# Order of the second K projection and the output projections in each head of a multi-head attention kernel

**Profiler page.** The page is one execution under the profiler, slowest core; times in us unless marked ns, Lnnn a source line. Parts: engine busy times, 40 slices in busy tenths (PEclk is TensorE's granted clock), DMA queues, the critical chain, the costliest instruction groups (busy, mean ns, idle before and its releaser), DMA issues.

```text
span 287.3 us, 5266 instructions; the slowest of 8 cores (286.2 to 287.3 us)
## 1 busy us (share of the span) xinstructions
PE 280.4 (98%) x1770; PEld 254.1 (88%) x1770; DVE 217.2 (76%) x447; ACT 186.3 (65%) x363; POOL 186.5 (65%) x155
## 2 busy tenths in 40 slices
PE   7899999999999999999999999999999999999995
PEld 7778888888989898989989898989898999899995
DVE  5778698787877778786877787777878686576874
ACT  1557597768696866667667657676665756684452
POOL 3603858574829097897969696979799795481200
PEclk9999999999999999999999999999999999999999
DMA  6951646757566454535576353547352514300002
GB/s 145 248 166 38 182 113 154 173 119 223 143 181 164 120 128 109 132 103 135 123 178 177 82 144 100 123 106 214 98 136 63 136 46 105 81 0 3 0 2 73
DMA packets 19690, 34.23 MB, mean 119 GB/s; under 512 B 4624, under 2 KB 6672, under 8 KB 19664
## 3 DMA queue, kind: packets, MB, share of 16 engines
q1 hardware_dynamic: 19136, 32.79, 44.7%
q0 software_dynamic: 384, 0.98, 1.4%
q10 hardware_dynamic: 144, 0.13, 0.1%
HBM read 13.70 MB, written 0.52 MB: 50 GB/s over the span
## 4 chain that ended last, share of the span: by engine, by line
PE 88%; DVE 3%; ACT 2%; DMA 2%; POOL 2%; issue 1%; SPq 0%; DVEq 0%; POOLq 0%; ACTq 0%
PE pj L804 41%; PE scores L804 18%; PE z_bank L939 17%; PE scores L970 4%; DMA raw_qkv<-wqkv 2%; PE pj L980 2%; PE pj L815 2%; PE scores L907 1%; PE z_bank L924 1%; ACT probsT_hi L645 1%; DVE probs L748 1%; PE pj L892 1%; DVE scores L739 1%; POOL probsT_lo L552 1%; PE scores L834 1%
## 5 line engine op out<-in xcount | busy, mean ns | idle before, releaser
L552 POOL TENSOR_TENSOR probsT_lo<-arena,probsT_hi 128x1024 fp32r<-128x1024 f32 (+3 forms) x60 | 92.3, 1569 | 53.1 <-ACT probsT_hi L645 53.1
L634 ACT ACTIVATE probs<-scores,neg_max 128x256 f32<-128x256 f32 (+3 forms) x60 | 47.8, 796 | 29.0 <-DVE neg_max L739 28.9
L739 DVE CUSTOM_DVE_ANT_0 scores<-scores,hidden_keys 128x256 f32<-128x256 f32 (+1 forms) x64 | 52.6, 824 | 14.0 <-PE scores L804 14.0
L748 DVE STREAM_TRANSPOSE probs<-probs 128x256 f32<-128x256 f32 (+3 forms) x60 | 50.5, 842 | 12.5 <-ACT probs L634 12.4
L645 ACT ACTIVATE probsT_hi<-arena 128x1024 fp32r<-128x1024 f32 (+3 forms) x60 | 42.4, 734 | 0.0
L620 ACT ACTIVATE v_hi<-pj 128x512 fp32r<-128x512 f32 x32 | 19.1, 598 | 29.1 <-PE pj L804 27.1
L804 PE MATMUL pj<-xT_hi,w_qk_hi 128*128 128x512 f32 x90 | 35.4, 393 | 0.0
L804 PE MATMUL pj<-xT_lo,w_qk_hi 128*128 128x512 f32 x90 | 35.4, 393 | 0.0
L939 PE MATMUL z_bank<-probsT_hi,v_hi 128*128 128x64 f32 (+3 forms) x112 | 35.1, 314 | 0.2 <-POOL probsT_lo L552 0.2
L939 PE MATMUL z_bank<-probsT_lo,v_hi 128*128 128x64 f32 (+3 forms) x112 | 35.2, 314 | 0.0
L939 PE MATMUL z_bank<-probsT_hi,v_lo 128*128 128x64 f32 (+3 forms) x112 | 35.2, 314 | 0.0
(11 more groups left out here) (124 smaller groups left out, 700.9 us busy)
## 6 DMA issues: line engine op xcount, KB each, us to landing
arena<-probs SPq DMA_DIRECT2D x228, 80.0 KB, 2.1
raw_qkv<-wqkv SPq DMA_DIRECT2D x24, 256.0 KB, 3.5
raw_ff<-w SPq DMA_DIRECT2D x3, 704.0 KB, 5.7
raw_o<-wo SPq DMA_DIRECT2D x8, 256.0 KB, 3.0
raw_ff<-w SPq DMA_DIRECT2D x2, 640.0 KB, 6.2
arena<-xk SPq DMA_DIRECT2D x4, 256.0 KB, 4.6
arena<-probs POOLq DMA_DIRECT2D x12, 80.0 KB, 2.9
stream<-xq SPq DMA_DIRECT2D x1, 512.0 KB, 7.0
```

The costliest lines, as they stand in the source:

```text
L552: gp.tensor_tensor(turned_probs("lo", r), cells_of(turned[h % 2], r), turned_probs("hi", r).bitcast(f32), ALU.subtract).then_inc(pl_done, 1)
L634: sc.activation(cells_of(probs[h % 2][:, :], i), by_cell(src), ACT.Exp, bias=neg_max[:, h, i:i + 1], scale=-1.0, accum_out=row).then_inc(s ...
L739: ve.tensor_tensor_reduce(out=tile, in0=tile, in1=hidden_keys[:, S - keys_of(i):], scale=1.0, scalar=LARGEST, op0=ALU.add, op1=ALU.min, ac ...
L748: ve.transpose(own, own).then_inc(tr_done, 1)
```

**Starting point.**

| | us |
|---|---|
| three measured times | 288.9, 305.5, 305.59 |
| median of them | 305.5 |
| profiled execution, its own time | 289.06 |
| profiled execution, span of the slowest core | 287.3 |
| spans of the eight cores in it | 286.2 to 287.3 |
| TensorE busy | 280.4 (98%) |
| VectorE busy | 217.2 (76%) |
| ScalarE busy | 186.3 (65%) |
| GpSimd busy | 186.5 (65%) |

**Reference program.**

```python
def _L0_attn_ref(x, W_K, W_Q, W_V, W_O):          # x 4x1024x256, 16 heads of 128
    k = jnp.einsum('ihd,bpd->biph', W_K, x)
    q = jnp.einsum('ihd,bpd->biph', W_Q, x)
    v = jnp.einsum('ihd,bpd->biph', W_V, x)
    scores = jnp.einsum('biph,biqh->biqp', k, q)
    mask = jnp.tril(jnp.ones((pos, pos), dtype=x.dtype))
    masked = scores * mask - jnp.float32(10000000000.0) * (1.0 - mask)
    attn = jax.nn.softmax(masked / jnp.sqrt(jnp.float32(d_head)), axis=-1)
    z = jnp.einsum('biqp,biph->biqh', attn, v)
    z_flat = jnp.transpose(z, (0, 2, 1, 3)).reshape(b, pos, -1)
    return jnp.einsum('df,bqf->bqd', W_O, z_flat)

x = x + _L0_attn_ref(_layernorm(x), W_K, W_Q, W_V, W_O)
x = x + _L0_ffn_ref(_layernorm(x), w1, w2, w3)    # gated, ternary weights, 704 hidden units
```

**Modification.** In the list of each engine the step `("QK", 1, 2)` moves: on TensorE and VectorE from between the two `O` steps to ahead of both; on ScalarE, which has no `O` steps, from behind the third `PH` step to ahead of it. The shared ring of banks follows the order of the lists. No instruction is added, taken out or changed in size.

```diff
 PE_HEAD = [
     ("S", 0, 0), ("S", 0, 1), ("AV", -2, 0), ("AV", -2, 1), ("S", 0, 2), ("S", 0, 3), ("AV", -2, 2), ("AV", -2, 3), ("V", 0, 0),
-    ("QK", 1, 0), ("QK", 1, 1), ("O", -2, 0), ("QK", 1, 2), ("O", -2, 1), ("V", 0, 1),
+    ("QK", 1, 0), ("QK", 1, 1), ("QK", 1, 2), ("O", -2, 0), ("O", -2, 1), ("V", 0, 1),
 ]
 ACT_HEAD = [
     ("S", 0, 0), ("S", 0, 1), ("W", 0, 4), ("W", 0, 5), ("S", 0, 2), ("S", 0, 3), ("AE", -2, 0), ("V", 0, 0), ("QK", 1, 0),
-    ("PH", -1, 0), ("QK", 1, 1), ("PH", -1, 1), ("PH", -1, 2), ("QK", 1, 2), ("V", 0, 1), ("PH", -1, 3),
+    ("PH", -1, 0), ("QK", 1, 1), ("PH", -1, 1), ("QK", 1, 2), ("PH", -1, 2), ("V", 0, 1), ("PH", -1, 3),
 ]
 DVE_HEAD = [
     ("S", 0, 0), ("V", -1, 1), ("S", 0, 1), ("TR", 0, 0), ("TR", 0, 1), ("S", 0, 2), ("S", 0, 3), ("TR", 0, 2), ("TR", 0, 3),
-    ("AE", -2, 0), ("V", 0, 0), ("R", 0, 0), ("QK", 1, 0), ("QK", 1, 1), ("O", -2, 0), ("QK", 1, 2), ("O", -2, 1),
+    ("AE", -2, 0), ("V", 0, 0), ("R", 0, 0), ("QK", 1, 0), ("QK", 1, 1), ("QK", 1, 2), ("O", -2, 0), ("O", -2, 1),
 ]
```

**Effect.** Run time went up by 1.1%.

| | before | after |
|---|---|---|
| median of the six measured times, us | 305.54 | 308.12 |
| lowest, us | 288.87 | 291.95 |
| profiled execution, its own time | 289.06 | 291.95 |
| span of its slowest core | 287.3 | 290.1 |

The ratio of after to before is 1.0109, 95% interval 1.0065 to 1.0152: slower by about 1.1%, or 3.1 us, and within 2%.

What follows compares the result with a forecast made beforehand. TensorE, busy all 15.54 us of a middle head's 15.54 us period, was taken to bound the kernel. A standstill of 12 x 0.4 = 4.8 us on 288.9 us gave 293.7 us, 1.7% slower; the range was 0.15 to 0.6 us a head.

Steps and rivals of the forecast that it cites:

- TensorE sets the time and no work changes: In a middle head TensorE is busy all 15.54 us of the period; the change removes no work, so gains nothing.
- The lateness of the bank: At V 1 in each head: QK 2's bank comes free at 164.69, 0.16 us behind V 1's due start of 164.53.
- The slack before: In the ring of three banks before the change, the slack was claimed to be half a microsecond or more.
- The standstill that follows from the lateness: At V 1, whose weight load waits too: with signal and load, TensorE stands still an estimated 0.4 us a head.
- Twelve times the same: V 1 follows the moved steps in 12 heads, so the loss sums to 12 x 0.4 = 4.8 us.
- The base of the sum: For the whole kernel, the loss was added to 288.9 us, the lowest measured time, which the profiled execution matches.

**Why the prediction was right about the cause and wrong in its size.**

**The main cause.** The change made the kernel 3.1 us slower, because V 1, the second step on V in a head, now follows QK 2, the second K projection, in a ring of three PSUM banks, and QK 2's bank is released after V 1 is due. TensorE stands still for it for 0.30 us in all but one of the 12 heads that have a V 1, and the period of a head went from 15.54 to 15.82 us. With the new order kept and only the first output projection moved to a bank outside the ring, the kernel took 288.68 us, a ratio of 0.9996 to the kernel before (0.9986 to 1.0005); with the same move of bank in the old order it took 289.0 us. That is the whole loss within what these runs can tell apart.

**TensorE sets the time and no work changes: held.** The same 5266 instructions run at the same clock, so only a hole could move the time.

**The lateness of the bank: held, to 0.01 us.** The forecast said that the bank would come free 0.16 us behind V 1's due start, by adding ScalarE's start 0.26 us behind the slot of QK 2, VectorE's 0.63 us later, and its 0.69 us. In the kernel after, these read 0.26 (133.10 against 132.84), 0.63 and 0.69, and the end at 134.42 is 0.15 us behind the 134.27 at which V 1 was due. The first of these had little room: ScalarE's step ahead of it is drawn from 132.30 to 133.15, past the 133.10 at which the hi part starts, where the forecast had counted it as over. That this hand-off decides was shown apart: with ScalarE's list put back as it was and TensorE's and VectorE's in the new order, ScalarE's hi part of QK 2 comes 0.46 us later, the head takes 0.45 us more, and the kernel 298.15 us.

**The slack before: overstated.** The forecast had half a microsecond or more. V 1's bank was then that of O 0, the first output projection, which VectorE released at 164.15, 0.38 us ahead of V 1's start at 164.53. Nothing in the sum used it.

**The standstill that follows from the lateness: mis-sized, the step that failed.** The forecast put 0.24 us on top of the 0.16 for the signal and the weight load, 0.4 us in a head. The head became 0.28 us longer. In the new order without the wait (the first output projection in the other bank) it takes 15.52 us, so the standstill itself is 15.82 - 15.52 = 0.30 us, of which the order gives back 0.02: 0.15 of lateness and 0.15 on top, not 0.24. The rows show why. The load starts 0.05 us behind the release (134.47 against 134.42) and lasts 0.19, but its whole length is not paid: in the stream a load starts 0.12 us ahead of its matmul (134.58 and 134.70), so the extra is about 0.05 + 0.12 us and not 0.05 + 0.19. The Trainium skill, TensorE: Matmul & The Clock Gate, section Architectural detail: the array is 16× 32×32, not 1× 128×128, says that a matmul may begin before its weight load has completed. The trace agrees as far as its drawn lengths go: the load of 134.58 is drawn to 134.77, and its matmul starts at 134.70.

**Twelve times the same: nearly.** One of the 12 heads lost only 0.06 us. It holds two small matmuls for the feed-forward part, ahead of the output projections in the new order, which already make that head 15.76 us long before the change; V 1 is due later there and the bank is almost in time. Another head, the first of the twelve, went from 16.10 to 16.44 us; up to 0.06 us of these 0.34 come with the order alone, as with the first output projection in the other bank this head takes 16.16 us. So the sum over the heads is 0.34 + 10 x 0.28 + 0.06 = 3.2 us. The stretches ahead of these heads and behind them are 0.1 and 0.15 us shorter in the profile after, which gives the 2.9 us between the two profiled executions (289.06 and 291.95); the cores of one execution differ by up to 0.9 us ahead of the loop, so these two are no effect of the change that can be told apart. The lowest measured times differ by 3.1 us. The forecast had 12 x 0.4 = 4.8.

**The base of the sum: wrong for the median.** The forecast added its 4.8 us to 288.9 us, the lowest of the three times before, and gave 293.7 us; 0.15 to 0.6 us a head make a range of about 290.7 to 296.1. The median of those three times was 305.5, and the median after is 308.12 us, outside that range. The median before plus the change, 305.5 + 3.1 = 308.6, would have been near it. From the lowest times, 288.87 before and 291.95 after, the change is 3.1 us, and 291.95 lies inside the range, 1.75 us below the forecast.

**What the busy share hides.** TensorE is shown 98% busy in both kernels, and in the head after 15.77 of 15.82 us, though it stands still for 0.30 us: the first matmul behind the hole is drawn 0.39 us long instead of 0.28, and the one ahead of it, started at 134.15, lasts on paper to 134.43. The Trainium skill, Perfetto Trace Analysis, section Tensor Engine Instruction (MATMUL, LD_WEIGHTS), says that the end of a matmul is estimated and not observed. The trace agrees: matmuls of this shape are drawn 0.28 us long though they start 0.12 us apart. Between the drawn matmuls 0.04 us of the hole are left (134.43 to 134.47), and the list of waits of the matmuls has no line for these holes; that of the weight loads has 12 waits for VectorE's lo part of K, 3.0 us, where it had one of 0.3 us before, and so shows 11 of the 12 heads.

**What to carry to other kernels.**

Where steps share a small ring of buffers, a change of order changes who follows whom in a buffer: list, for every step, the predecessor in its bank before and after, and add up the hand-off (here matmul to ScalarE 0.26, to VectorE 0.63, its work 0.69 us) against the time the next user is due. A step with a long hand-off needs enough work of the bottleneck between itself and the next user of its bank: two output projections of 0.71 us cover 1.42 us, the hand-off takes 1.58. If the order is wanted for another reason, one step moved to a bank that is idle at that time takes the wait away, here for nothing.

**What was not expected of the hardware.**

A late release of 0.15 us cost TensorE 0.30 us of standstill, not 0.4: of the 0.24 us of signal and weight load (0.05 and 0.19), only some 0.15 came on top of the lateness. With ScalarE's old list and TensorE's new one the lateness is larger and the extra the same: 137.17 + 0.69 = 137.86 against a due start of 135.83 + 1.43 = 137.26 is 0.60 us late, and the head is 16.27 - 15.52 = 0.75 us longer than in the new order without the wait, again 0.15 more.
